# The first head's scores of each tile from one half of the TensorE rows

## The diff under test

For the first head of each tile (h == 0) both matmuls read the queries from the lower half of `qT` and the keys from the lower half of `kT`. The wait for the transfers moves from the first head to the second one (h == 1). The transfers themselves and all other heads stay as they were.

```diff
                     if h:
                         pe.wait_ge(p_sb, t * H + h)
+                        if h == 1:
+                            pe.wait_ge(q_swapped, t * 32 + 32)
                     else:
                         pe.wait_ge(qx_sb, t + 1)
-                        pe.wait_ge(q_swapped, t * 32 + 32)
                         pe.wait_ge(u_sb, t + 1)
                         if t:
                             pe.wait_ge(qe_sb, t)
                     pair = slice((h // 2) * P, (h // 2 + 1) * P)
                     first = t // TPB * KC
                     for n in range(2):
-                        half = slice(n * DH, (n + 1) * DH)
-                        q = qT if h % 2 == n else qT_swap
+                        half = slice(n * DH, (n + 1) * DH) if h else slice(0, DH)
+                        q = qT if h % 2 == n or h == 0 else qT_swap
                         ins = pe.matmul(ps[:, 0, n * 512:(n + 1) * 512], q[half, pair],
                                         kT[half, first + 4 * n:first + 4 * n + 4, :].rearrange("p c k -> p (c k)"),
                                         start=True, stop=True)
```

## The computation

```python
q = (xn @ Wq).reshape(b, n, HEADS, DIM_HEAD).transpose(0, 2, 1, 3) * scale
kv = cn @ Wkv
k, v = (kv[..., :DIM_HEAD], kv[..., DIM_HEAD:])     # one key head for all query heads
sim = jnp.einsum('bhid,bjd->bhij', q, k)
attn = jax.nn.softmax(sim, axis=-1)
out = jnp.einsum('bhij,bjd->bhid', attn, v)
```

## Where the time went without the edit

| what | value |
|---|---|
| median of 3 timed executions | 1413.94 us (1412.51 to 1418.18) |
| profiled execution: its own time | 1412.68 us |
| profiled execution: span | 1410.9 us |
| TensorE matmul busy | 1209.4 us (86%) |
| VectorE busy | 982.7 us (70%) |
| ScalarE busy | 704.3 us (50%) |
| GpSimd busy | 642.1 us (46%) |
| score matmuls (line 1830) | 512 instructions, two for each matmul of the program |

### One profiled run, no edit

One profiled execution on the slowest core, in us unless ns is written; L12 is line 12 of the kernel. 1 busy time (PEld: TensorE's weight loads), 2 busy tenths in 40 slices (PEclk: granted clock), 3 DMA queues, 4 the chain that ended last, 5 costly groups with the idle time before them and its releaser, 6 DMA issues.

```text
span 1410.9 us, 23940 instructions
## 1 busy us (share of the span) xinstructions
PE 1209.4 (86%) x7630; PEld 888.3 (63%) x7630; DVE 982.7 (70%) x4037; ACT 704.3 (50%) x1308; POOL 642.1 (46%) x658
## 2 busy tenths in 40 slices
PE   6989979977999999999999999998999988755554
PEld 3564655764676678567766776677677765643443
DVE  6653324449768986898689769976997686477454
ACT  2232125424456775676468647764776486533000
POOL 1000000000255754665366546564657465777776
PEclk9999999999999999999999999999999999977777
DMA  9013010000265654665466546564646465766765
GB/s 352 2 44 139 1 49 0 1 19 1 62 182 150 179 193 132 177 188 152 132 179 181 154 131 186 151 175 133 178 139 197 129 181 147 205 194 192 204 201 168
DMA packets 68289, 196.89 MB, mean 140 GB/s; under 512 B 12273, under 2 KB 23889, under 8 KB 67538
## 3 DMA queue, kind: packets, MB, share of 16 engines
q0 software_dynamic: 51536, 169.06, 41.7%
q1 hardware_dynamic: 15362, 22.23, 4.5%
q10 hardware_dynamic: 1280, 4.20, 1.2%
HBM read 189.15 MB, written 2.10 MB: 136 GB/s over the span
## 4 chain that ended last, share of the span: by engine, by line
PE 51%; DVE 25%; ACT 10%; issue 5%; DMA 4%; POOL 3%; DVEq 2%; POOLq 0%; ACTq 0%
PE ps L1568 17%; PE ps L1870 9%; PE ps L1597 7%; PE ps L1830 6%; DVE nmx L1091 5%; DVE region L931 5%; DMA region<-in_table,experts 3%; ACT T L489 3%; PE ps L1591 3%; POOL region L308 3%; PE ps L1852 3%; DVE T L1133 2%; ACT T L495 2%; DVE topi L1141 2%; PE ps L1902 2%
## 5 line engine op out<-in xcount | busy, mean ns | idle before, releaser
L308 POOL DMA_INDIRECT region<-in_table,experts x640 | 635.3, 993 | 672.2 <-issue 425.9
L1870 PE MATMUL ps<-region 128*128 128x256 f32 x1260 | 317.8, 405 | 75.1 <-DVE region L952 44.8
L1870 PEld LDWEIGHTS ps<-region 128*128 128x128 f32 x1260 | 248.4, 203 | 152.4 <-ACT region L452 51.8
L931 DVE CUSTOM_DVE_ANT_0 region<-region,xc 128x256 f32<-128x256 f32 x640 | 235.4, 422 | 64.9 <-DMA region<-in_table,experts 61.6
L1091 DVE TENSOR_REDUCE nmx<-ps 128x1 f32<-128x1024 f32 x128 | 156.5, 1223 | 99.9 <-PE ps L1830 96.6
L495 ACT ACTIVATE T<-ps 128x1024 f32<-128x1024 f32 x128 | 130.2, 1017 | 127.4 <-PE ps L1597 127.3
L1597 PE MATMUL ps<-ident,T 128*128 128x128 f32 x1088 | 149.1, 282 | 39.3 <-ACT T L489 36.7
L452 ACT ACTIVATE region<-ident,hdot 128x128 f32<-128x128 f32 x560 | 173.3, 389 | 15.8 <-DVE hdot L941 14.5
L489 ACT ACTIVATE T<-ps,nmx 128x1024 f32<-128x1024 f32 x128 | 142.5, 1113 | 75.5 <-DVE nmx L1091 74.5
L1597 PEld LDWEIGHTS ps<-ident,T 128*128 128x128 f32 x1088 | 120.1, 143 | 94.6 <-ACT T L489 56.5
L1830 PE MATMUL ps<-kT,T 64*128 64x512 f32 x256 | 145.4, 648 | 17.9 <-ACT T L489 10.4
(11 more groups left out here) (203 smaller groups left out, 1602.1 us busy)
## 6 DMA issues: line engine op xcount, KB each, us to landing
region<-in_table,experts POOLq DMA_INDIRECT x640, 3.7
qT_swap<-T ACTq DMA_DIRECT2D x16, 256.0 KB, 3.7
w2ox<-in_ctx SPq DMA_DIRECT2D x1, 2048.0 KB, 14.1
region<-in_Wff SPq DMA_DIRECT2D x1, 2048.0 KB, 7.9
vecs<-in_vecs POOLq DMA_DIRECT2D x1, 1152.0 KB, 8.0
T<-in_x SPq DMA_DIRECT2D x1, 1024.0 KB, 5.6
region<-in_WkT SPq DMA_DIRECT2D x1, 1024.0 KB, 8.3
T<-in_Wk SPq DMA_DIRECT2D x1, 1024.0 KB, 10.3
```

The lines of the kernel that those rows point to most:

```text
L308: pool.indirect_dma_start(rows[:, slot, :], None, a["table"], bass.IndirectOffsetOnAxis(experts[:, g * TOPK + i:g * TOPK + i + 1], 0)).the ...
L931: ins = dve.tensor_tensor_reduce(rows[:, slot, 0:D], rows[:, slot, 0:D], xc[:], 1.0, 0.0, ALU.mult, ALU.add, hdot[:, j:j + 1])
L1870: pe.matmul(expert_sum, rows[:, slot, 0:P], rows[:, slot, D:2 * D], start=False, stop=(j == NE - 1), skip_group_check=True).then_inc(rows_ ...
```

## Forecast, written ahead of the run

The chain itself was taken to bound the kernel at the first head's scores. Plus 7 us in seven later tiles, minus 0.6 in the first, less 0.8 for slack, gave plus 5.6: 1419.5 us, range 1413.0 to 1424.0 us.

## On the chip

Run time went up by 0.55%.

The changed kernel took 1420.99 us (median of 10 executions, 1419.21 to 1425.29) and the kernel before 1413.65 us (10 executions, 1410.24 to 1418.35) beside it. The ratio is 1.0055, with a 95% interval from 1.0041 to 1.0068: slower, by about 7.3 us in the medians. Timed once more, it took 1423.29 us (6 executions) against 1412.80 us (17 beside it), ratio 1.0060 (1.0038 to 1.0082).

The account below looks back on a forecast made before the run.

Parts of the forecast that it names:

- the wait for the transfers ends last only in the first tile: First head's scores: the swapped queries' transfer ends a wait once in the whole span, for 3.0 us, in the first tile.
- its scores can start about 1.5 us earlier: First tile: scores next need the gated hidden layer, done at 201.18 us, so can start about 1.58 us before 202.76.
- 0.6 us was predicted: First tile: gains 1.58 us from the earlier start and pays 1.0 us for longer scores, minus 0.6 us.
- the way to the slower side: All eight tiles: no delay swallowed, the first tile's earlier start only lengthens a later wait; each pays 1.0 us, about 1422.5 us.
- the two matmuls can't overlap in one half: First head's scores, all eight tiles: four passes in a row, some 2.1 us in place of 1.13, 1.0 us more per tile.
- The term: First head's scores: four passes of about 0.53 us in a row, 1.0 us more per tile, plus 7 us in seven later tiles.
- slack later in a turn swallows about 0.8 us in all: Later in a turn: VectorE and ScalarE wait for TensorE there, so about 0.8 us of the delay is taken off.
- the sum: Whole kernel: plus 7 us in seven later tiles and minus 0.6 us in the first, plus 6.4 us before slack.
- small knock-ons: Whole kernel: unspecified small extra delays, counted with 1.0 us in all eight tiles to reach about 1422.5 us.
- Within half a per cent: Whole kernel: time within 0.5% of the kernel before, chance 0.62; the forecast was 0.4% slower.
- the case with 0.34: Whole kernel: slower than the kernel before by over 0.5%, chance 0.34.

## Review

### Why the prediction held on the whole, and where it missed

The main cause of the measured 7.3 us (1420.99 against 1413.65 us) is the lost overlap. Two matmuls that ran side by side in the two halves of the rows now stand in a row: 1.95 us instead of 1.13, in all eight tiles, and in seven of them nothing is gained for it. Start by start, and net of 0.6 us that the first tile gains, that accounts for 5.1 us. Making the second matmul wait for the first, with both halves still in use, cost 1.14 to 1.16 us in each later tile, which shows that it is the overlap and not the shared half. The Trainium skill ("TensorEngine Tiling (Array Packing)", Key Properties) says that different tiles of the array can execute weight loads and matmuls in parallel; the trace agrees, with the pair starting within 0.01 us of each other in the kernel before.

The rest, about 2 us in those medians and more when it was timed again, is put down to TensorE's clock. In the profile of the changed kernel it fell to half right behind the first scores of two tiles, at 1.40 and 1.38 us each. Over five profiles in which the first head's passes ran in one half at a time, such falls stood behind the first scores at 7 of 30 places (six tiles in each), at 1.33 to 1.68 us each. That is about 2 us an execution, by an estimate from these counts. Where both halves worked, none of 18 places fell. With spare matmuls, whose results nobody reads, in the empty half in the later tiles, the kernel took 1417.88 us against 1423.29 us for the changed kernel beside it, and in its profile no fall stood behind the first scores. That is 5.1 us over the 1412.80 us of the kernel before.

Point by point:

- That the wait for the transfers ends last only in the first tile, and that its scores can start about 1.5 us earlier, held. The wait went from 2.98 us (for the transfer) to 1.54 us (for the gated hidden layer). Net of the longer scores the first tile gained 0.61 us; 0.6 us was predicted. It kept the gain, where the way to the slower side had a later wait take it back. With the wait put back the first tile lost 1.44 us instead, part of it to a clock fall; the kernel took 1424.22 us, but the interval of its ratio (1.0046 to 1.0101) overlaps those of the changed kernel.
- That the two matmuls can't overlap in one half held, and its size was a little too large: 1.0 us a tile was predicted and 0.77 to 0.84 us measured. The term took every pass to follow 0.53 us after the one before. That is only the step behind the first pass, the one step that a pair of matmuls side by side has; in a row of four the first step is 0.50 us and the next two are 0.43 us. Seven tiles cost 5.7 us, not 7.
- That slack later in a turn swallows about 0.8 us in all held in kind, and its size changes from profile to profile. In the first profile of the changed kernel its lag behind the kernel before fell by 0.16 us at most over the rest of a turn; in its second it fell by 0.50 us in the sixth tile's turn, and with spare matmuls in the later tiles by 0.68 us in the seventh's. Putting the ninth of the sixteen heads of each tile in one half as well cost another 0.82 to 0.85 us in seven of eight tiles, so that head, in the middle of a turn, has no slack of its own.
- The step that failed is that the sum had no term for the clock: it let all other work run at its old speed, and the way to the slower side counted only "small knock-ons". In the place of nothing the runs show the falls above, and it is to them that the step from the 5.1 us of the passes to the 7.3 us measured is put down. The time lies in the range, 1.5 us above the forecast, because the passes came out smaller and the clock was left out; that two errors partly cancelled is luck.
- Within half a per cent was called the likeliest case, at 0.62; the measured 0.55% (0.41 to 0.68) lies just past that line, so the case with 0.34 is the one that the median falls in.

What stays open: clock falls that stand far from the first scores. One is at 1182 to 1194 us in the last turn, in both profiles of the changed kernel and in those of three variants, the one with spare matmuls in the later tiles too (1.6 us there); with the wait put back one stands at 1197 us, and the kernel before and the one with spare matmuls in every tile have none there. Within a profile the falls begin and end on the marks of one even raster in time, and in the five profiles that fell at 1182 to 1194 us the matmuls ahead of the fall (of the reciprocals) began 1.5 to 2.1 us before a mark of it; in the three others they began 0.6, 1.1 and 2.9 us before one. By these eight profiles, what shifts the work in time can bring or take such a fall. The second profile of the changed kernel has another at 304 to 307 us, worth 1.25 us, which its first one lacks. The 5.4 us between the last two medians are therefore not all shown to be falls behind the first scores, and how many falls an execution without a profile had is not shown.

### What to carry to other kernels

Before a transfer is removed by making two matmuls share one part of the array, look up how often it ends a wait: here once in the span, for 3 us, while the overlap it feeds saves 0.8 us in every tile. Price passes in a row from a long row, not from the one step that a pair shows. And where a stretch of TensorE is thinned out, read the granted clock of the stretch behind it as well: the matmuls that pay may be untouched ones.

### What the runs showed of the hardware

- The clock can fall behind a stretch in which TensorE was busy nearly all the time: 1.82 of 1.90 us, in passes of one half of the rows, and then 0.55 of full speed for 3.6 us. The engine had idled 0.87 us ahead of those passes, for VectorE, in the kernels that kept their clock as well. Busy time does not tell the two apart: 1.87 of 1.90 us ahead of a fall, and 1.84 of 1.90 us with both halves at work and no fall behind. The Trainium skill ("TensorE: Matmul & The Clock Gate", Part 1) says that a hardware block sets the clock by how busy the engine has recently been. Both levels that it names, 1.2 and 2.4 GHz, are in the traces (1.00 in those passes; 0.50 from 204 us on, with the wait for the transfers put back).
- Whether such a fall comes also hangs on where the passes lie in time. The falls of a profile begin and end on the marks of one even raster in time. With the first head's passes in one half at a time, the seven places where they start 1.99 to 2.46 us ahead of a mark fell and the 23 others did not; with both halves at work none of five at 2.00 to 2.26 us did.
- More matmuls took less time: 56 more instructions in the seven later tiles than in the changed kernel (two spare matmuls a tile, and the weight loads and passes that belong to them), and a median 5.4 us lower.
- Of four score passes in a row in one half the second starts 0.50 us after the first and the others 0.43 us apart, whether the other half works beside them or not (starts at 706.47, 706.97, 707.40 and 707.83 us with spare matmuls beside them).
- The kernel before has clock falls of its own (at 204.7 to 211.6 us in its profile), and its granted clock changes from execution to execution: of the 17 executions in the second timing, the five at 1418.1 us and above had a mean granted clock of 0.959 to 0.961, and the other twelve, 1411.1 to 1415.7 us, of 0.961 to 0.965.
